# Weighted values behind the scores and transposes of their step, in a fused attention and feed-forward block

**Profiler page.** One profiled execution on the slowest core, in us unless ns is written; L12 is line 12 of the kernel. 1 busy time (PEld: TensorE's weight loads), 2 busy tenths in 40 slices (PEclk: granted clock), 3 DMA queues, 4 the chain that ended last, 5 costly groups with the idle time before them and its releaser, 6 DMA issues.

```text
span 767.8 us, 11954 instructions
## 1 busy us (share of the span) xinstructions
PE 735.1 (96%) x4480; PEld 565.8 (74%) x4480; DVE 393.0 (51%) x1004; ACT 385.5 (50%) x914; POOL 133.0 (17%) x150
## 2 busy tenths in 40 slices
PE   7998799999999999999889999899999999999995
PEld 5776577776777677776578887688887888788884
DVE  4755666666667666577543232452226422363335
ACT  4664766766776666676646554422224222322230
POOL 0000110315132050301834223210000000000003
PEclk9999999999999999999999999999999999999998
DMA  9201413335521364302579944421110011000201
GB/s 313 100 1 28 138 59 79 83 85 127 152 79 57 90 185 138 77 10 71 121 151 196 229 165 149 167 83 41 69 56 0 0 55 55 0 1 26 84 1 56
DMA packets 59719, 68.67 MB, mean 89 GB/s; under 512 B 33552, under 2 KB 35600, under 8 KB 59536
## 3 DMA queue, kind: packets, MB, share of 16 engines
q1 hardware_dynamic: 53456, 49.05, 21.1%
q0 software_dynamic: 6208, 18.88, 10.6%
HBM read 59.53 MB, written 14.68 MB: 97 GB/s over the span
## 4 chain that ended last, share of the span: by engine, by line
PE 89%; DVE 4%; ACT 3%; POOL 1%; issue 1%; DMA 1%; SPq 0%; POOLq 0%; DVEq 0%; ACTq 0%
PE bank L1386 15%; PE bank L1387 15%; PE bank L1177 12%; PE bank L1253 9%; PE bank L1393 7%; PE bank L1394 7%; PE bank L1192 6%; PE bank L1236 6%; PE bank L1274 5%; PE bank L1211 5%; ACT probs L728 1%; DVE probs L935 1%; PE bank L1285 1%; PE bank L1139 1%; PE bank L1355 1%
## 5 line engine op out<-in xcount | busy, mean ns | idle before, releaser
L728 ACT ACTIVATE probs<-probs,neg_max 128x128 f32<-128x128 f32 (+3 forms) x256 | 140.4, 553 | 11.4 <-DVE neg_max L935 11.4
L1051 DVE SCALAR_TENSOR_TENSOR hid<-bank,u_scale,silu 128x512 f32<-128x512 f32 x64 | 48.0, 751 | 171.7 <-PE bank L1387 166.6
L935 DVE CUSTOM_DVE_ANT_0 probs<-bank,causal 128x128 f32<-128x128 f32 (+3 forms) x256 | 111.6, 484 | 35.5 <-PE bank L1236 35.5
L1386 PE MATMUL bank<-xT_hi,gateT 128*128 128x512 f32 x256 | 101.4, 396 | 5.4 <-DVE xT_lo L1060 3.5
L1387 PE MATMUL bank<-xT_lo,gateT 128*128 128x512 f32 x256 | 100.2, 391 | 0.0
L1386 PE MATMUL bank<-xT_hi,upT 128*128 128x512 f32 x256 | 100.1, 391 | 0.0
L1387 PE MATMUL bank<-xT_lo,upT 128*128 128x512 f32 x256 | 100.0, 391 | 0.0
L1253 PEld LDWEIGHTS bank<-ident,probs 128*128 128x128 f32 x640 | 74.3, 143 | 27.7 <-issue 14.8
L1253 PE MATMUL bank<-ident,probs 128*128 128x128 f32 x640 | 89.2, 280 | 4.2 <-ACT probs L728 1.9
L835 ACT ACTIVATE silu<-bank,g_scale 128x512 f32<-128x512 f32 x64 | 44.1, 689 | 95.5 <-PE bank L1387 95.4
L841 ACT ACTIVATE hid_hi<-hid 128x512 fp32r<-128x512 f32 x58 | 36.7, 632 | 109.6 <-DVE hid L1051 109.6
(11 more groups left out here) (101 smaller groups left out, 1161.0 us busy)
## 6 DMA issues: line engine op xcount, KB each, us to landing
scan_buf<-in_L_ffn_gate_w_dram SPq DMA_DIRECT2D x4, 1024.0 KB, 5.2
scan_buf<-in_L_ffn_up_w_dram SPq DMA_DIRECT2D x4, 1024.0 KB, 5.2
scan_buf<-in_L_ffn_down_w_dram SPq DMA_DIRECT2D x4, 1024.0 KB, 5.7
y_scratch<-z_tok SPq DMA_DIRECT2D x16, 256.0 KB, 4.1
x_tok<-y_scratch SPq DMA_DIRECT2D x4, 1024.0 KB, 6.5
w_int<-in_L_ffn_gate_w_dram POOLq DMA_DIRECT2D x16, 256.0 KB, 3.1
w_int<-in_L_ffn_up_w_dram POOLq DMA_DIRECT2D x16, 256.0 KB, 3.1
w_int<-in_L_ffn_down_w_dram POOLq DMA_DIRECT2D x16, 256.0 KB, 3.8
```

Of the source, the lines that this page charges most:

```text
L728: nc.scalar.activation(probs[qb][:, j, :], probs[qb][:, j, :], ACT.Exp, bias=neg_max[:, qb, j:j + 1], scale=-1.0, accum_out=row_sum[:, qb, ...
L935: nc.vector.tensor_tensor_reduce(out=probs[qb][:, j, :], in0=score[j][:, first:first + w], in1=causal[:, S - w:S], scale=-SCALE, scalar=-F ...
L1051: nc.vector.scalar_tensor_tensor(out=hid[:, i % 2, :], in0=bank[:, :], scalar=u_scale[:, i:i + 1], in1=silu[:, i % 2, :], op0=ALU.mult, op ...
L1386: nc.tensor.matmul(acc[n][:, :], w[:, c, cols], form(xT_hi[:, c, :]), start=c == 0, stop=False)
```

**Starting point.**

| | before |
|---|---|
| median of 3 runs | 771.08 us (769.91 to 772.17) |
| profiled execution | 769.91 us, span 767.8 us |
| mean granted TensorE clock | 0.989 |
| TensorE matmul busy | 735.1 us, 96% of the span |
| VectorE busy | 393.0 us, 51% |
| ScalarE busy | 385.5 us, 50% |
| weighted values (L1274) | 768 matmuls, first 34.8 us, last 382.7 us |

**Reference program.**

```python
qkv = einsum('bsd,ed->bse', x, w_qkv) + b_qkv
scores = einsum('bhqd,bhkd->bhqk', q, k) / sqrt(32) + causal
out = einsum('bhqk,bhkd->bhqd', softmax(scores), v)
x = layernorm(x + einsum('bsd,ed->bse', out, w_out) + b_out)
g = einsum('bsh,ih->bsi', x, (gate_w - 128) * gate_scale[:, None])
u = einsum('bsh,ih->bsi', x, (up_w - 128) * up_scale[:, None])
x = layernorm(x + einsum('bsi,hi->bsh', silu(g) * u, (down_w - 128) * down_scale[:, None]))
```

**Modification.** Weighted values of step 8, and those of the previous group at step 0, are issued behind the scores and the transposes of their step and ahead of its filling, instead of ahead of the scores. Those of step 12 stay where they are.

```diff
                 for s in range(STEPS):
-                    for m in products_at(STEPS) if s == 0 and G > 0 else ():
-                        weighted_values(G - 1, m)
                     if s in SCORE_STEPS:
-                        for m in products_at(s):
-                            weighted_values(G, m)
                         ahead, qbs = SCORE_STEPS[s]
                         if G + ahead < GROUPS:
                             scores(G + ahead, qbs)
...
                     if s == INVERSE_STEP:
                         transpose_inverse(G)
-                    for m in products_at(s) if s not in SCORE_STEPS else ():
+                    for m in products_at(STEPS) if s == 0 and G > 0 else ():
+                        weighted_values(G - 1, m)
+                    for m in products_at(s):
                         weighted_values(G, m)
                     for _ in range(counts[s]):
                         next(between_tasks)
```

**Estimate beforehand.** The prediction took TensorE to bound the attention groups, where the change acts. From 771.1 us it added 3.4 us for seams at 31 places and took off 2.0 us of waits, giving 772.5 us, range 768.5 to 776.

**Effect.** The kernel now needs 0.83% more time.

The kernel became slower: 778.14 us (median of 6 runs, 774.47 to 780.03) against 771.19 us of the kernel before in the same comparison (769.91 to 772.17). The ratio is 1.0083, 95% interval 1.0055 to 1.011, which is +6.4 us (4.2 to 8.5); the medians themselves differ by 6.95 us. The lowest run of the changed kernel lies above the highest one of the kernel before.

What follows compares the result with a forecast made beforehand.

Steps and rivals of the forecast that it cites:

- within 0.3%: Whole kernel: time stays within 0.3% of the kernel before, given a chance of 0.4.
- slower: Whole kernel: it becomes slower, given a chance of 0.4; faster by over 0.3% was given 0.2.
- TensorE as the bound, and the order counting only through its seams: Attention groups: VectorE and ScalarE have slack, so order matters only through TensorE's seams and its few waits for others.
- Projections to scores cost as much as projections to weighted values: Step's first seam: projections to scores should cost about the 0.32 us of projections to weighted values, so nothing is added.
- 0.11 us more at each place: Eight transposes take 0.96 us before weighted values, 0.85 us before a projection; 31 places give 3.4 us, all on the path.
- 2 us given back at waits, because the scores start earlier: Waits for xT_lo and thin last two groups: scores up to 0.78 us earlier shrink TensorE's waits, 2 us together.
- The late end of the last weighted values costs little: Last weighted values: their later end costs little, as VectorE first has four maxima to do; no size given.

**Why the prediction was wrong.**

The prediction was 772.5 us, with a range of 768.5 to 776, from a cost of 3.4 us where TensorE goes from one set of matmuls to the next (a seam), less 2.0 us of waits given back. Measured were 778.14 us, +6.4 us by the ratio 1.0083 (1.0055 to 1.011). The direction was right, though "within 0.3%" had been given the same chance as "slower"; the seam cost was sized too small, and the give-back did not come as a net gain.

**The main cause** is one more change of tile form on TensorE at each of 31 places. Transposes and projections use the full 128x128 array, weighted values 128x32 tiles, scores 32x128 tiles. With the weighted values ahead of the scores the form changes three times in a step, behind the transposes four times, and the step takes 3.34 us instead of 3.14 us, with no named wait in it. Four other kernels show that the number of changes decides. With the weighted values between scores and transposes, three changes, the step took 3.14 us and the kernel 771.84 us against 771.79 us. With one product ahead of the scores and one behind the transposes, five changes, the step took 3.47 us and the kernel 781.36 us, ratio 1.013, more than the change although half of the work was back in its old place. With the weighted values of step 8 alone moved the kernel took 775.60 us, and with those behind that step's projections, four changes but no transposes just ahead of the weighted values, 776.15 us.

What one more change costs depends on the overlap that it takes away: by the steps above it was 0.20 us for the fourth, 0.13 us for the fifth, and 0.16 us with the set behind the projections.

**TensorE as the bound, and the order counting only through its seams:** right for the groups with projections to fill in. Other engines' work was the same, and moving scores and weighted values without a further change of form cost nothing (ratio 1.0008, interval 0.9994 to 1.0021). In the last group, which has no filling, the order also decides what TensorE does while it would wait.

**Projections to scores cost as much as projections to weighted values:** right, 0.32 us both.

**"0.11 us more at each place", for transposes followed by weighted values:** this is the term that failed first; the place cost 0.20 us. It set 0.96 us, from transposes behind projections at step 12, against 0.85 us, from transposes behind scores at step 8. The two sets differed in what came before them as well. Transposes behind projections take 0.79 us to the next projection, so the like-for-like cost of having weighted values next is 0.96 - 0.79 = 0.17 us. Added to 0.85 us this is 1.02 us, and 1.03 us were measured. The second projection behind weighted values starts another 0.02 us later. These rows of the kernel before, step 10, held the missing number:

```profile
225.34 1.03 PE L1253 MATMUL bank<-ident,probs 128*128 128x128 f32 x8
226.13 0.47 PE L1177 MATMUL bank<-xT_hi,wT_hi 128*128 128x512 f32 x1
```

**2 us given back at waits, because the scores start earlier:** wrong as a net gain. TensorE's four waits for xT_lo, the low part of the next sequence's transposed input, went from 4.3 to 4.2 us. They stand behind the scores of step 3, which did not move: ahead of the longest one VectorE still works through the maxima of those scores. In the last group the mechanism worked and was outweighed. A wait of 0.6 us for the maxima went, and the exponentials came 0.78 us earlier. But the weighted values of step 8 had been done while ScalarE made the exponentials; now TensorE waited for ScalarE first (1.5 us became 2.6 us) and did them later. With step 8 alone moved, and so without the earlier scores, that group took 1.5 us more; with both moved it grew by 0.76 us, from 14.56 to 15.32 us. The prediction had no term for this.

An estimate of the sum from the profiles: 3.96 us at the 22 places of groups 4 to 14, 1.3 us at the 7 places ahead of them at the same 0.18 us, and 0.8 us in the last group make 6.0 us, near the 6.4 us of the ratio. The nearness is in part luck, since the total also holds differences of the granted clock that the seams do not explain. The two profiled spans differ by 5.2 us, and they do not lose clock at the same places. These rows give the stretch, its length, the busy time of each engine, the granted clock (PEclk), the DMA share and GB/s, first for the kernel before:

```profile
80.00:90.00 10.00, 6.54 (x55) 4.43 (x54) 7.64 (x25) 6.10 (x16) 1.26 (x1) 0.83 0.49 182
400.00:410.00 10.00, 10.00 (x45) 8.07 (x44) 3.32 (x4) 5.84 (x11) 7.50 (x6) 1.00 0.57 139
```

and then for the changed one:

```profile
80.00:90.00 10.00, 6.67 (x66) 4.86 (x64) 8.89 (x32) 7.38 (x22) 2.36 (x3) 1.00 0.58 206
400.00:410.00 10.00, 8.07 (x29) 6.19 (x28) 2.88 (x5) 5.93 (x9) 9.45 (x6) 0.83 0.49 101
```

A clock of 0.83 means that a part of the stretch ran at the lower of the two levels, 1.2 GHz. In the first stretch TensorE had waited 2.39 us for VectorE before and 2.38 us after the change, and only the kernel before lost clock. In the second a wait of 1.93 us stands there in both, 399.64 us and 403.20 us being its ends, and only the changed kernel lost clock.

**The late end of the last weighted values costs little:** not contradicted. With those of step 0 between scores and transposes the kernel kept its time; how much their still later place costs by itself was not measured apart.

**What stays open:** the runs of the changed kernel fall in two sets, 774.47 to 775.26 us at a mean granted clock of 0.989 to 0.991, and 778.05 to 780.03 us at 0.982 to 0.986. The first set is 3.3 to 4.1 us above the median before, the second 6.9 to 8.8 us. Only an execution of the first set was profiled, so where the second loses its clock is not known, nor whether the new order makes that loss more frequent.

**What to carry to other kernels.**

Where TensorE is the bound, write its order down as a list of tile forms and count the changes. In this kernel a set of small tiled matmuls was cheapest next to another set that changed the form anyway (3.14 us a step), and dearer between two full-size sets (3.34 us); its distance from its data mattered only in the last group, where a wait was seen. A seam is to be priced from a pair of rows with the same neighbours on both sides. And small movable work is to be left where an engine waits with nothing else to do: in the last group its move cost 1.5 us at one place, against 0.2 us elsewhere.

**What was not expected of the hardware.**

- A change of tile form loses the overlap of two sets: a projection started 0.24 us before the modelled end of the transposes and 0.16 us before that of a projection, where the form stayed, and the next set 0.06 to 0.08 us before it where the form changed, the same at every pair of forms in the rows.
- Splitting one set of 16 matmuls (0.78 us) into two of 8 with other sets between them cost 0.57 + 0.35 = 0.92 us, so 0.14 us for being entered twice.
- The same stretch of work with the same wait ahead of it ran once at a granted clock of 0.83 and once at 1.00, and it was not always the same kernel that lost: the one before at 80 to 90 us, the changed one at 400 to 410 us.
